# Turning the low-rank activations by VectorE and DRAM in place of TensorE

### What does this kernel compute?

```python
x = x + _L0_cond_ref(...)             # base product, top 2 of 8 adapters per token
# _L1_cond_ref, F = 1376, RANK = 16, SCALE = 0.5
def lora_add(base, inp, A, B):
    Ab = A[layer_idx][lora_indices]
    Bb = B[layer_idx][lora_indices]
    t = jnp.einsum('bri,bni->bnr', Ab, inp)
    return base + jnp.einsum('bor,bnr->bno', Bb, t) * SCALE
gate = lora_add(x @ W_gate.T, x, A_gate, B_gate)
up = lora_add(x @ W_up.T, x, A_up, B_up)
act = jax.nn.silu(gate) * up
down = lora_add(act @ W_down.T, act, A_down, B_down)
x = x + down
```

### Which lines change?

t and td, masked and split, are turned in blocks of 32 x 32 by VectorE (`turn_t`, `turn_td`), stored to DRAM by four DMAs and loaded back by one (`place_t`, `place_td` on SyncE). Only td of the last two tiles is still turned by TensorE. A of gate and up is gathered to a buffer `a_sb`, and ScalarE copies it beside W gate (`place_a`) once t of the tile before is summed. The order in SyncE's slot changes, and on TensorE the waits for t and td stand at later places.

```diff
-            def gather_a(two):
+            def gather_a(two, to=None):
                 for j, e in enumerate(two):
-                    sp.dma_start(wg[:, :, 2 * R1 * j:2 * R1 * j + 2 * R1].bitcast(F32),
-                                 a_dram[bass.ds(e, 1)].rearrange("e p (k c) -> (e p) k c", c=2 * R1)).then_inc(a_landed, 16)
+                    if to is None:
+                        sp.dma_start(wg[:, :, 2 * R1 * j:2 * R1 * j + 2 * R1].bitcast(F32),
+                                     a_dram[bass.ds(e, 1)].rearrange("e p (k c) -> (e p) k c", c=2 * R1)).then_inc(a_landed, 16)
+                    else:
+                        sp.dma_start(to[:, j], a_dram[bass.ds(e, 1)].rearrange("e p c -> (e p) c")).then_inc(a_landed, 16)
+
+            def place_t(i):
+
+
+                sp.wait_ge(t_turn_done, i + 1)
+                for q in range(BPT):
+                    sp.dma_start(t_dram[:, :, SEQ * q:SEQ * q + SEQ].rearrange("n r t -> r n t"),
+                                 t_turned[SEQ * q:SEQ * q + SEQ]).then_inc(t_stored, 16)
+                sp.wait_ge(t_stored, 64 * i + 64)
+                sp.dma_start(st[:].bitcast(F32), t_dram.rearrange("(g n) r t -> (n r) g t", g=2)).then_inc(st_landed, 16)
+
+            def place_td(i):
+                sp.wait_ge(td_turn_done, i + 1)
+                for q in range(BPT):
+                    sp.dma_start(td_dram[:, :, SEQ * q:SEQ * q + SEQ].rearrange("n r t -> r n t"),
+                                 td_turned[SEQ * q:SEQ * q + SEQ]).then_inc(td_stored, 16)
+                sp.wait_ge(td_stored, 64 * i + 64)
+                sp.dma_start(sd[:].bitcast(F32), td_dram.rearrange("n r t -> (n r) t")).then_inc(sd_landed, 16)
...
-                if has(at, 1):
-                    two = adapters(i + 1)
-                    sp.wait_ge(t_summed, i + 1)
-                    gather_a(two)
                 if at >= 2 and has(at, -1):
                     earlier_two = adapters(i - 1)
                     sp.wait_ge(adn_copied, i - 1)
                     gather_adn(earlier_two)
                 if has(at, 1):
+                    two = adapters(i + 1)
+                    if at >= 1:
+                        sp.wait_ge(a_copied, i)
+                    gather_a(two, a_sb)
+                if has(at, 0):
+                    place_t(i)
+                if at >= 2 and has(at, 0):
+                    place_td(i - 2)
+                if has(at, 1):
                     sp.wait_ge(up_summed, NB * i + 1)
                     gather_b(two, 0)
                     sp.wait_ge(up_summed, NB * i + 2)
                     gather_b(two, 1)
+                    sp.wait_ge(up_summed, NB * i + 3)
+                    gather_b(two, 2)
                 if at >= 2 and has(at, 0):
                     sp.wait_ge(out_summed, i - 1)
                     gather_bd(earlier_two)
                 elif at == NT:
                     sp.wait_ge(up_summed, NB * NT)
                     gather_bd(earlier_two, last_bd, last_bd_landed)
-                if has(at, 1):
-                    sp.wait_ge(up_summed, NB * i + 3)
-                    gather_b(two, 2)
...
+            def place_a(i):
+                act.wait_ge(t_summed, i)
+                act.wait_ge(a_landed, 16 * NA * (i + 1))
+                nc.scalar.copy(wg[:, :, 0:AW].rearrange("p k (a c) -> p k a c", a=NA),
+                               a_sb[:].rearrange("p a (k c) -> p k a c", k=2 * KD)).then_inc(a_copied, 1)
...
-            def take(i, first, n):
-
-                dve.wait_ge(all_turned, i + 1)
-                nc.vector.tensor_copy(turned_sb[:, first:n].rearrange("p n c -> p (n c)"),
-                                      turned_ps[:, first * P:n * P]).then_inc(turned_done, 1)
+            def turn_t(i):
+                after(dve, t_stored, 64 * i)
+                dve.wait_ge(t_lo_done, NA * (i + 1))
+                nc.vector.transpose(t_turned[:].rearrange("p n t -> p (n t)"),
+                                    t_rep[:].rearrange("p g a h r two -> p (g a h r two)").bitcast(F32)).then_inc(t_turn_done, 1)
+
+            def turn_td(i):
+                after(dve, td_stored, 64 * i)
+                dve.wait_ge(td_lo_done, i + 1)
+                nc.vector.transpose(td_turned[:].rearrange("p n t -> p (n t)"),
+                                    td_rep[:].rearrange("p a h r two -> p (a h r two)").bitcast(F32)).then_inc(td_turn_done, 1)
+
+            def take_last_td(n):
+                dve.wait_ge(last_td_turned, n)
+                nc.vector.tensor_copy(sd[:], turned_ps).then_inc(last_sd_done, 1)
...
-            def turn(i, at):
-
-                if has(at, 0):
-                    pe.wait_ge(t_lo_done, NA * (i + 1))
-                    for g in range(2):
-                        mm = nc.tensor.transpose(turned_ps[:, g * P:g * P + P],
-                                                 t_rep[:, g].rearrange("p a h r two -> p (a h r two)").bitcast(F32), ident[:])
-                if at >= 2:
-                    pe.wait_ge(td_lo_done, i - 1)
-                    mm = nc.tensor.transpose(turned_ps[:, 2 * P:3 * P], td_rep[:].rearrange("p a h r two -> p (a h r two)").bitcast(F32),
-                                             ident[:])
-                mm.then_inc(all_turned, 1)
+            def turn_last_td(i):
+
+                pe.wait_ge(td_lo_done, i + 1)
+                nc.tensor.transpose(turned_ps, td_rep[:].rearrange("p a h r two -> p (a h r two)").bitcast(F32),
+                                    ident[:]).then_inc(last_td_turned, 1)
...
-            def low_rank_out(i, banks, bd, landed, need):
+            def low_rank_out(i, banks, bd, landed, need, at):
                 pe.wait_ge(landed, need)
-                pe.wait_ge(turned_done, i + 3)
+                if at >= NT:
+                    pe.wait_ge(last_sd_done, at - NT + 1)
+                else:
+                    pe.wait_ge(sd_landed, 16 * (i + 1))
                 nc.tensor.matmul(banks[0], sd[:], bd[:, 0:DH], start=False, stop=True, skip_group_check=True)
                 nc.tensor.matmul(banks[1][:, 0:D - DH], sd[:], bd[:, DH:], start=False, stop=True,
                                  skip_group_check=True).then_inc(out_summed, 1)
 
             def slot(i, s, at):
                 if has(at, 0):
-                    pe.wait_ge(a_landed, 16 * NA * (i + 1))
+                    if at == 0:
+                        pe.wait_ge(a_landed, 16 * NA)
+                    else:
+                        pe.wait_ge(a_copied, i)
                     pe.wait_ge(xs_lo_done, i + 1)
                     after(pe, silu_done, NB * i - 1)
                     base(i, s, 0, 0).then_inc(t_summed, 1)
@@ -1228,23 +1281,26 @@
                 if has(at, 0):
                     after(pe, h1_done, NB * i - 1)
                     base(i, s, 0, 1)
-                    turn(i, at)
                     after(pe, silu_done, NB * i)
                     base(i, s, 1, 0)
-                    pe.wait_ge(turned_done, i + 1)
+                    if at == 0:
+                        pe.wait_ge(x1_ready, KD * NCH)
+                    if at < 2:
+                        after(pe, h1_done, NB * i)
+                        base(i, s, 1, 1)
+                    pe.wait_ge(st_landed, 16 * i + 16)
                     rank_part(i, s, 0, 0, gate_summed)
                     rank_part(i, s, 0, 1, up_summed)
-                    if at == 0:
-                        pe.wait_ge(x1_ready, KD * NCH)
                     rank_part(i, s, 1, 0, gate_summed)
-                    after(pe, h1_done, NB * i)
-                    base(i, s, 1, 1)
+                    if at >= 2:
+                        pe.wait_ge(h1_done, NB * i)
+                        base(i, s, 1, 1)
                     rank_part(i, s, 1, 1, up_summed)
-                    if at >= 2:
-                        low_rank_out(i - 2, down_ps, bd_sb, bd_landed, 64 * (i - 2) + 64)
                     pe.wait_ge(silu_done, NB * i + 1)
                     base(i, s, 2, 0)
                     rank_part(i, s, 2, 0, gate_summed)
+                    if at >= 2:
+                        low_rank_out(i - 2, down_ps, bd_sb, bd_landed, 64 * (i - 2) + 64, at)
                     pe.wait_ge(h1_done, NB * i + 1)
                     base(i, s, 2, 1)
                     rank_part(i, s, 2, 1, up_summed)
@@ -1255,17 +1311,17 @@
                     down(NT - 2, NF // 2, NF)
```

More of the change, by code:

```diff
@@ L71, in build @@
     act_dram = scratch("act_scratch", (P, FP))
+    t_dram, td_dram = scratch("t_scratch", (2 * NA * 2, 2 * R1, P)), scratch("td_scratch", (NA * 2, 2 * R1, P))
     a_dram = scratch("a_scratch", (E1, P, KD * 2 * 2 * R1))
@@ L115, in build @@
         yx = sb("yx", [P, D])
-        turned_sb = sb("turned_sb", [P, 3, P], F32R)
-        st, sd = turned_sb[:, 0:2], turned_sb[:, 2]
+        st = sb("st", [P, 2, P], F32R)
+        sd = sb("sd", [P, P], F32R)
         t_rep = sb("t_rep", [P, 2, NA, 2, R1, 2], F32R)
@@ L181, in build @@
```

(31 more changed lines are left out.)

### Where does the old version spend its time?

The page is one execution under the profiler, slowest core; times in us unless marked ns, Lnnn a source line. Parts: engine busy times, 40 slices in busy tenths (PEclk is TensorE's granted clock), DMA queues, the critical chain, the costliest instruction groups (busy, mean ns, idle before and its releaser), DMA issues.

```text
span 989.8 us, 18337 instructions
## 1 busy us (share of the span) xinstructions
PE 974.5 (98%) x5476; PEld 873.1 (88%) x5476; DVE 416.6 (42%) x958; ACT 217.6 (22%) x331; POOL 236.4 (24%) x455
## 2 busy tenths in 40 slices
PE   7999999999999999999999999999999999999997
PEld 5878788899999999999999999999999999999997
DVE  5786654443333333333333333333333333333332
ACT  4544444221111111111111111111111111111111
POOL 2001101232222222222222222222222222223112
PEclk9999999999999999999999999999999999999999
DMA  7789977877666666776666666767666666666643
GB/s 281 277 278 212 328 269 230 227 190 198 187 186 192 193 190 192 193 193 193 190 177 191 184 189 185 191 182 193 188 188 191 179 185 182 188 182 195 174 142 99
DMA packets 156979, 197.58 MB, mean 200 GB/s; under 512 B 88403, under 2 KB 117844, under 8 KB 155540
## 3 DMA queue, kind: packets, MB, share of 16 engines
q1 hardware_dynamic: 110304, 99.36, 37.7%
q10 hardware_dynamic: 29092, 53.05, 17.4%
q0 software_dynamic: 17552, 44.79, 14.2%
HBM read 137.48 MB, written 59.64 MB: 199 GB/s over the span
## 4 chain that ended last, share of the span: by engine, by line
PE 94%; DMA 3%; DVE 2%; issue 0%; ACT 0%; SPq 0%; DVEq 0%; ACTq 0%
PE acc L1188 26%; PE rot L1091 9%; PE rot L1092 9%; PE rot L1093 9%; PE acc L1091 7%; PE acc L1092 7%; PE acc L1093 7%; PE aux L1091 4%; PE aux L1092 4%; PE aux L1093 4%; DMA bd_scratch<-parts 2%; PE rot L1165 2%; PE aux L1165 1%; PE acc L1165 1%; PE rot L1173 1%; DMA a_sb<-a 1%
## 5 line engine op out<-in xcount | busy, mean ns | idle before, releaser
L1188 PE MATMUL acc<-wd,z_hi 128*128 128x272 f32 x1364 | 227.7, 288 | 0.0
L1188 PEld LDWEIGHTS acc<-wd,z_hi 128*128 128x128 f32 x1364 | 195.0, 188 | 0.8
L1091 PE MATMUL rot<-wg,xs_hi 128*128 128x480 f32 (+3 forms) x384 | 145.1, 378 | 0.0
L1092 PE MATMUL rot<-wg,xs_hi 128*128 128x480 f32 (+3 forms) x384 | 144.0, 375 | 0.0
L1093 PE MATMUL rot<-wg,xs_lo 128*128 128x480 f32 (+3 forms) x384 | 143.8, 374 | 0.0
L1188 PE MATMUL acc<-wd,z_lo 128*128 128x272 f32 x682 | 140.8, 287 | 0.0
L482 POOL DMA_DIRECT2D out<-res x124 | 62.2, 502 | 202.2 <-DVE res L1020 189.6
L1188 PEld LDWEIGHTS acc<-wd,z_lo 128*128 128x128 f32 x682 | 106.4, 188 | 0.0
L450 POOL DMA_DIRECT2D xt_in<-x_scratch x128 | 69.0, 539 | 155.0 <-issue 155.0
L458 POOL DMA_DIRECT2D res<-xt_scratch x124 | 68.7, 555 | 74.1 <-DMA out<-res 69.0
L543 ACT CAST xs_hi<-xt_in 128x512 fp32r<-128x512 f32 x32 | 19.8, 620 | 299.2 <-issue 292.1
(11 more groups left out here) (235 smaller groups left out, 1452.8 us busy)
## 6 DMA issues: line engine op xcount, KB each, us to landing
act_scratch<-y ACTq DMA_DIRECT2D x31, 704.0 KB, 4.2
z<-act_scratch ACTq DMA_DIRECT2D x124, 176.0 KB, 4.4
b_sb<-b_scratch SPq DMA_DIRECT2D x128, 128.0 KB, 2.6
b_sb<-b_scratch SPq DMA_DIRECT2D x128, 120.0 KB, 2.4
b_sb<-b_scratch SPq DMA_DIRECT2D x128, 96.0 KB, 2.4
adn_sb<-adn_scratch SPq DMA_DIRECT2D x64, 176.0 KB, 4.8
x_scratch<-y_out SPq DMA_DIRECT2D x8, 1024.0 KB, 5.2
xt_in<-x_scratch POOLq DMA_DIRECT2D x128, 64.0 KB, 2.3
```

The lines of the kernel that those rows point to most:

```text
L1091: nc.tensor.matmul(out, wh, xh, start=first, stop=False, skip_group_check=True)
L1092: nc.tensor.matmul(out, wh, xl, start=False, stop=False, skip_group_check=True)
L1188: mm = nc.tensor.matmul(down_ps[h], part[:, f], wd[:, w, h * DH:(h + 1) * DH], start=(f == 0 and part is z_hi and w == 0), stop=False, ski ...
```

### How long did it take before?

| what | before |
|---|---|
| median of 3 runs | 986.99 us (986.78 to 991.52) |
| profiled execution | 991.3 us, span 989.8 us |
| TensorE (PE) busy | 974.5 us, 98% of the span |
| VectorE (DVE) busy | 416.6 us, 42% |
| ScalarE (ACT) busy | 217.6 us, 22% |
| GpSimd (POOL) busy | 236.4 us, 24% |
| DMA, mean | 200 GB/s; 156,979 packets, 88,403 of them under 512 B |
| granted clock of TensorE | 0.999 |

### Faster or slower?

Run time went up by 7.5%.

The changed kernel takes 1062.72 us (median of 5 runs, 1057.91 to 1064.58) against 987.6 us (median of 5), a ratio of 1.0746 (95% interval 1.0721 to 1.077). The profiled execution is the one of 1057.91 us.

The account below looks back on a forecast made before the run. The prediction took TensorE, busy 98% of the span, to bound the kernel. It summed 987 - 10 + 55 + 5 = 1037 us, between 985 and 1075 us, with 0.75 for slower by over 0.5%.

Parts of the forecast that it names:

- The turns hold TensorE for 0.33 us per tile: Three transposes per tile leave TensorE, which they hold for about 0.33 us; 10 us over 30 tiles, all on the path.
- t goes through SyncE behind its gathers and makes TensorE wait about 1.8 us per tile: Before the first low-rank matmul: a new wait of 0 to 4 us, taken as 1.8 us, 55 us over 30 tiles.
- The trip's terms: SyncE's 9.5 us until t's first store, 1.35 us for four stores, landing and load 2.1 to 4.2 us each.
- The first two tiles lose about 5 us: At the start no down matmuls hide the trip of t through DRAM, costing about 5 us for both tiles together.
- td, which follows t through SyncE, just fits: td takes the same SyncE queue after t and just arrives in time, before the third block.
- ScalarE has room for the copy: VectorE and ScalarE were said to have room for the added transposes and the copy; no cost was put on it.
- The sum, 1037 us: Whole kernel: 987 us less 10 for the transposes, plus 55 for waits and 5 for the first two tiles.

### Why the kernel became slower, and what the prediction had right and wrong

The main cause is the order of work in two queues, SyncE's and ScalarE's, which in these traces do their work in program order. SyncE carries t to DRAM and back behind its gathers: t was turned at 542.92 us and its first store was issued at 548.72 us, and TensorE waited for t in each of the 32 tiles, 58.4 us in all. Close behind lies ScalarE's copy of A, which stands ahead of the high part of x, the split of act and silu, and waits for a gather that SyncE also issues late. Each by itself doesn't explain the time: with only the trip of t moved, ahead of the gathers of A down and A, the kernel took 1146.8 us, with only the copy of A moved, behind two silu, 1062.5 us, and with both moved 998.5 us, against 1062.7 us as changed and 987.6 us before. With t turned by TensorE again it took 1031.1 us, and with the copy moved as well 989.8 us. So the trip of td costs some 2 us net there, and that of t nothing in the loop once it starts early (685.8 us for 27 tiles, 686.0 before; the other 11 us lie in the first tiles). What costs the time is where the trip of t and the copy of A stand in their queues. The bytes ahead of the stores add to it: with the gathers of A down and A cut to an eighth in the loop, the stores were issued as late but landed in 2.4 us, not 3.7, and the kernel took 1017.1 us.

The Trainium skill says in "PSUM — Partial Sum Buffer", section "Engine vs sequencer instructions", that the queues of ScalarE, VectorE and GpSimd are strictly first in, first out. The trace agrees: with the trip of t put first, ScalarE stood 19.29 us until the gather of A had landed, started the copy at 563.57 us and the next two copies at 564.10 and 564.62 us, and came to silu at 566.57 us, while TensorE waited for it. In "DMA: Bandwidth & Descriptors", section "Anatomy of one DMA — SWDGE (gpsimd) path", the Trainium skill says that DMA engines wait for no semaphore, the issuing sequencer does. The trace of the changed kernel agrees for SyncE: from the end of its last store issue at 550.74 us to the load of t at 553.17 us it issued nothing else.

- **The turns hold TensorE for 0.33 us per tile.** Nearly so: with both orders mended a tile without a wait takes 25.14 us (start of the mask of t at 878.37 and 903.51 us) against 25.40 us before, 0.26 us less.
- **t goes through SyncE behind its gathers and makes TensorE wait about 1.8 us per tile.** Right in place and size: the tiles behind the first two wait 50.5 us together, 1.68 us each. From the issue of the last gather of B to the first store of t 9.5 us were added up and 9.7 us passed (538.99 to 548.72 us). The stores were put at 2.1 to 4.2 us to land and took 3.7 us, the load 2.1 us. The trip's terms add up to 15.1 to 19.3 us, not 15.2 to 19.3, which changes nothing.
- **The first two tiles lose about 5 us.** Too small: they wait 4.54 and 3.32 us for t, 7.9 us together, and tile 4 begins 8.1 us late.
- **td, which follows t through SyncE, just fits.** It did in the changed kernel, where no wait for it stood in the loop, but probably only because the waits for t gave it time: with t back on TensorE it made 26.6 us of waits, and with the copy of A moved behind two silu as well it made none.
- **ScalarE has room for the copy.** This step failed. ScalarE was busy 22% of the time, but what a copy costs there is the time it stands for its input. ScalarE stood 503.3 us at that copy, ahead of work that TensorE needs. In the changed kernel this is hidden behind the wait for t, as moving the copy alone took nothing off (1062.5 us); with the wait for t gone it cost 148 us (1146.8 us against 998.5 us with the copy moved too).
- **The sum, 1037 us.** The sign and the mechanism held, and the waits for t came to 58.4 us where 60 had been put, but 26 us were missing: the sum has no term for what a wait costs beyond its own length. In the profiled execution the 27 tiles of the loop took 58.1 us more than before. The recorded waits make 47.8 us of it. A restart costs 0.27 us beside each: matmuls at 525.10 and 527.50 us start 2.40 us apart, where 0.235 us is a step and 2.00 us are recorded as idle, and the next step, 0.28 us to 527.78 us, is 0.10 us too long; over the loop that is 7.3 us. In seven of the 27 tiles the granted clock fell to 1.2 GHz, each time in or just behind a wait of 1.79 us or more, and the matmuls took 10.3 us longer. The 702 matmuls of 480 columns took 153.1 us by their steps, 151.4 before, for a reason that stays open. The turns give back about 9 us, which leaves 58 us. The other missing part is no term of the loop: the medians lie 75.1 us apart and the two profiled spans 66.5 us, and no trace shows where these 8.6 us lie.

The 10 us of the clock are not a price that would go by itself. With only the copy of A moved the clock fell in two tiles of the loop instead of seven, yet the loop took 743.2 us against 744.1, as the waits for t in it grew to 54.3 us.

### What carries over to other kernels?

Before a busy engine is relieved by a trip through another queue, write down at which point of the tile that queue gets to it and what its instructions stand waiting for; the busy share says nothing on it. A wait that is removed uncovers the next one, so judge two reorderings by all four combinations: here each alone gave nothing or made it worse, and the two together took 64 us off. A stall of TensorE can cost more than its length: here 47.8 us of waits in the loop came with 7.3 us of restarts and 10.3 us of matmuls at the lower clock.

### What was not expected of the hardware?

The granted clock fell behind some waits of about 2 us but not all: after 2.00 us at 527.50 us it did, after 2.45 us at 829.78 us and 2.11 us at 857.30 us it did not. With t first, where TensorE waited for silu and td as well, the mean granted clock was 0.957 against 0.983 in the changed kernel. Reading the numbers of two adapters holds SyncE for as long as several issues: in the kernel with t first 1.5 us passed from the load of t (issued by 556.95 us) to the next gather at 558.43 us, and 1.6 us from the end of that one (559.33 us) to the gather of A at 560.95 us, with no issue between them, and the copies that SyncE waits for at these places had been done by 537.77 us.
